# Both expert choices added straight into x by VectorE, with the row statistics on ScalarE

## The chip, the cores and the metric

The kernel runs on one core of one Trainium2 chip. The metric is the device time of one launch, in microseconds. The median of three runs of the kernel before is 1236.55 us (1234.94 to 1244.65). The engines have short names in the profile: PE is TensorE, DVE is VectorE, ACT is ScalarE, POOL is GpSimd, SP is SyncE, which here issues most of the transfers.

## The reference, cut to what matters

x has 4096 tokens of 256 numbers. A feed-forward block, an attention block and a second feed-forward block follow one another:

```python
x = x + 0.5 * ffn(layernorm(x))
x = x + attn(layernorm(x))
x = x + 0.5 * ffn(layernorm(x))
```

A feed-forward block is a shared part plus a mixture of experts, in which each token takes two of eight experts:

```python
probs = softmax(x @ w_router.T)
expert_weight, expert_idx = top_k(probs, 2)
expert_weight /= sum(expert_weight)
inter = square(relu(binned @ w1.T)); outb = inter @ w2.T
moe_out = zeros.at[sorted_tok].add(outb * sorted_w)
sh = square(relu(x @ ws1.T)); shared_out = sh @ ws2.T
return shared_out + moe_out
```

So each token ends up with x + 0.5 shared + g0 y0 + g1 y1, where y0 and y1 are its rows from its two experts and the gates g0 and g1 hold the factor 0.5. What the change touches is that last sum, and the mean and variance of the new x that the layer norm of the attention block needs.

## The kernel before, in words

x stays in SBUF for the whole launch as `x_all`, 32 tiles of 128 tokens by 256. The program is three blocks with a barrier of all engines between them: the first feed-forward block (`f1`, up to 376 us), the attention block, and the second feed-forward block (`f2`, from 896 us). Both feed-forward blocks are one function, `ffn`; `store` is true in the second alone.

`ffn` works through 8 groups of 4 tiles. It routes the tokens, copies their rows to the experts' places in DRAM (`slots_x`), runs the shared part of groups 0 to 5 meanwhile, then runs 36 steps of expert work, whose result rows GpSimd scatters to `slots_y` in DRAM. The shared part of groups 6 (`EARLY`) and 7 is kept for the end, to lie beside the last stage, in which the rows come back.

That last stage is what the change is about. It has 16 parts `u` of 2 tiles. For each part:

- SP issues two loads of 256 KB, the rows of either choice, from `slots_y` into one of four buffers (`YS`; two lie in `y_low`, two in `wide`). Load `u` waits until part `u - 4` has been added to x (`c_added`). In `f2`, SP also issues a store of two finished parts (512 KB) behind every second load, eight in all, in the same queue.
- ACT, `scale(u)` (L797): multiplies the first choice by its gate in place, two instructions of 128x256.
- DVE, `mix(u)` (L1036): adds the second choice times its gate to that, two instructions of 128x256.
- POOL, `sum_up(u)` (L1198): adds the result to x, one instruction of 128x512, once the shared part has been added there (`out_added`).
- DVE, `moments(u)` (L1043), in `f1` alone: `bn_stats` of the two new tiles of x.

Nothing sets the order but the text: each engine's instructions run in the order in which they are written, and each waits for its semaphores. Between the parts stand, for the shared part of group 7 and its four blocks `f`: the relu and the copy of ACT (L729, L733), the square of DVE (L920), the rest of POOL (L1192) and the matmuls of PE (L529, L542). `add(q)` (L930) adds the shared part to x. In `f1`, a chain of 26 small DVE instructions (L169 to L198), each waiting for the one before, makes mean, inverse root and shift from the statistics, and then the barrier ends the block. Attention has statistics of another kind for its own output: `mean(i)` and `spread(i)` on ACT (L1615, L1622), each an ACTIVATE with an accumulator that a second instruction reads, and the short `rsqrt_squares` behind them.

Of the kernel before, what the change touches and what calls it, by code (L numbers as in the profile page):

```python
# [11 lines left out]
ALU = mybir.AluOpType  # L12
# [11 lines left out]
GT = 4  # L24
# [140 lines left out]
def rsqrt_rows(ch, v, k, tmp):  # L165

    st = k["st"][:, :].rearrange("p (n s) -> p n s", s=6)
    var, t = tmp[:, 0:TILES], tmp[:, TILES:2 * TILES]
    ch.link(v.tensor_tensor(t, st[:, :, 1], st[:, :, 4], ALU.subtract))  # L169
    ch.link(v.tensor_tensor(t, t, t, ALU.mult))  # L170
    ch.link(v.tensor_tensor(var, st[:, :, 2], st[:, :, 5], ALU.add))
    ch.link(v.tensor_scalar(var, var, 1.0 / D, EPS, ALU.mult, ALU.add))
    ch.link(v.scalar_tensor_tensor(var, t, 0.25, var, ALU.mult, ALU.add))
    ch.link(v.tensor_tensor(t, st[:, :, 1], st[:, :, 4], ALU.add))
    ch.link(v.tensor_scalar(k["mean"][:, :], t, 0.5, None, ALU.mult))
    inverse_root(ch, v, k, tmp)
# [139 lines left out]
def ffn(nc, a, k, sem, sb, ph, store):  # L316
# [23 lines left out]
    with ExitStack() as c:  # L340
# [48 lines left out]
        raw_in, split_hi, split_lo = s("raw_in"), s("split_hi"), s("split_lo")  # L389
        mem_in, conv_in, q_in, theta_in, wo_in = (s(n + "_in") for n in ("mem", "conv", "q", "theta", "wo"))  # L390
        fold_done, fold_hi, q_folded, q_hi = s("fold_done"), s("fold_hi"), s("q_folded"), s("q_hi")
        c_scaled, c_mixed, c_added, stored = s("c_scaled"), s("c_mixed"), s("c_added"), s("stored")

        def xn(m, i):
            at = ring(m) * XW2 + i * RW
# [59 lines left out]
        def y_rows(u):  # L455
            b, width = u % YS, TOP * PART * D
            ap = y_low[:, b * width:(b + 1) * width] if b < YS // 2 else wide[:, XW2 + (b - YS // 2) * width:XW2 + (b - YS // 2 + 1) * width]
            return ap.rearrange("p (j n d) -> p j n d", j=TOP, n=PART)
# [7 lines left out]
        with nc.Block() as block:  # L466
# [224 lines left out]
            def _(act):  # L691
# [96 lines left out]

                def scale(u):
                    act.wait_ge(y_in[u % YS], 16 * TOP * (u // YS + 1))
                    if u == 0:
                        act.wait_ge(gate_ready, 1)
                    for i in range(PART):
                        y = y_rows(u)[:, 0, i, :]
                        act.activation(y, y, ACT.Copy, scale=gate[:, u * PART + i:u * PART + i + 1]).then_inc(c_scaled, 1)  # L797

                normal(0)
                high(0)  # L800
# [64 lines left out]
                        high_hidden(EARLY, f - 1)  # L865
                high_hidden(EARLY, FSB - 1)
                high(GROUPS + 1)
                for u in range(FSB):
                    scale(u)
                for f in range(FSB):  # L870
                    relu(GROUPS - 1, f)
                    if f:
                        high_hidden(GROUPS - 1, f - 1)
                    scale(FSB + f)
                high_hidden(GROUPS - 1, FSB - 1)
                for u in range(2 * FSB, PARTS_Y):
                    scale(u)

            @block.vector
            def _(v):  # L880
# [148 lines left out]


                def mix(u):
                    for i in range(PART):
                        v.wait_ge(c_scaled, PART * u + i + 1)
                        y0, y1 = (y_rows(u)[:, j, i, :] for j in range(TOP))
                        at = TILES + u * PART + i
                        v.scalar_tensor_tensor(y0, y1, gate[:, at:at + 1], y0, ALU.mult, ALU.add).then_inc(c_mixed, 1)  # L1036

                def moments(u):
                    if store:
                        return  # L1040
                    v.wait_ge(c_added, u + 1)
                    for i in range(u * PART, (u + 1) * PART):
                        ins = v.bn_stats(k["st"][:, 6 * i:6 * i + 6], k["x"][:, i * D:(i + 1) * D])  # L1043
                    return ins

                def normal(m):
                    G = PREP[m] * GT
# [95 lines left out]
                add(EARLY)  # L1143
                mix(2)
                mix(3)
                moments(0)
                moments(1)
                for f in range(FSB):
                    square(GROUPS - 1, f)
                    mix(FSB + f)  # L1150
                    moments(2 + f)
                for u in range(2 * FSB, PARTS_Y):
                    mix(u)
                    moments(u - 2)
                    if u == 2 * FSB + 1:
                        add(GROUPS - 1)
                moments(PARTS_Y - 2)
                last = moments(PARTS_Y - 1)
                if not store:
                    ch.link(last)  # L1160
                    rsqrt_rows(ch, v, k, root)

            @block.gpsimd
            def _(g):
# [26 lines left out]
                    g.wait_ge(hh_ready, q * FSB + f + 1)  # L1191
                    g.tensor_tensor(hl[f][:, :], h[f][:, :], hh[f][:, :].bitcast(F32), ALU.subtract).then_inc(hl_ready, 1)  # L1192

                def sum_up(u):
                    g.wait_ge(c_mixed, PART * (u + 1))
                    g.wait_ge(out_added, 2 * (u * PART // GT + 1))
                    xs = k["x"][:, u * PART * D:(u + 1) * PART * D].rearrange("p (n d) -> p n d", n=PART)
                    g.tensor_tensor(xs, xs, y_rows(u)[:, 0, :, :], ALU.add).then_inc(c_added, 1)  # L1198

                for f in range(FSB):  # L1200
                    rest(EARLY, f)
                for u in range(FSB):
                    sum_up(u)
                for f in range(FSB):
                    rest(GROUPS - 1, f)
                    sum_up(FSB + f)
                for u in range(2 * FSB, PARTS_Y):
                    sum_up(u)

            def keep_shared(sp):  # L1210

# [743 lines left out]
```

## Time and profile before

| | |
|---|---|
| median of 3 runs | 1236.55 us |
| lowest and highest | 1234.94, 1244.65 us |
| the profiled execution, its own time | 1236.17 us |
| its span, from the first instruction to the last | 1234.4 us |
| DVE busy | 912.8 us (74%) |
| ACT busy | 735.1 us (60%) |
| POOL busy | 758.6 us (61%) |
| last stage of `f1`: first `mix` to the end of the statistics' chain | 331.49 to 375.74 us |
| last stage of `f2`: first `mix` to the last sum | 1189.19 to 1226.04 us |

The busy shares are means over three blocks with different limits and say little about one stage. The two last stages are 44 and 37 us of the span, and the rest of the program is the same in both kernels. In a row of the timeline the first number is the start, the second the time taken; where instructions of one kind are merged (x2, x4), the time is from the first's start to the last's end. The time of one instruction overlaps the next one's a little, so the distance from start to start is what an instruction costs its engine.

### The profile page before, as it was taken

What the parts mean: (1) busy time and instruction counts of PE and PEld (TensorE: products, weight loads), DVE (VectorE), ACT (ScalarE), POOL (GpSimd) and SP (SyncE); (2) the same over time, 40 slices, a digit from 0 to 9 for tenths busy, and PEclk for the clock granted to TensorE, in tenths of its full rate; (3) what the DMA queues carried; (4) which work ended last, traced back from release to release, by engine and by line L of the source; (5) the groups of instructions that cost most, each with busy time, mean ns of one, the idle gap of its engine ahead of it and who ended that gap; (6) DMA issues with size and microseconds to landing.
All of it is one profiled execution on the core that took longest, in us unless ns stands there. A gap on an engine that the chain in (4) does not pass through costs nothing. (4 is left out here: it accounts for less than half of the span.)

```text
span 1234.4 us, 20695 instructions
## 1 busy us (share of the span) xinstructions
PE 1010.8 (82%) x5784; PEld 799.4 (65%) x5784; DVE 912.8 (74%) x1786; ACT 735.1 (60%) x1318; POOL 758.6 (61%) x656
## 2 busy tenths in 40 slices
PE   0789978999735699998999999987568996999971
PEld 0578868999624555555565565643257886999961
DVE  5557865786592499999998989899855786666565
ACT  1345534655642787787877878778234553555562
POOL 4346513554662598887979797988335651555575
PEclk9889979999977999999999999999878997999996
DMA  5612254443450000000000000000062224444266
GB/s 172 248 65 91 71 168 157 139 139 112 148 168 3 3 2 4 2 5 2 4 2 4 2 4 2 2 2 2 1 239 74 95 72 115 146 143 137 98 204 230
DMA packets 80890, 101.09 MB, mean 82 GB/s; under 512 B 17680, under 2 KB 69136, under 8 KB 80656
## 3 DMA queue, kind: packets, MB, share of 16 engines
q1 hardware_dynamic: 66880, 63.94, 17.0%
q0 software_dynamic: 13056, 35.80, 8.0%
q8 instruction: 54, 0.88, 0.3%
q14 instruction: 52, 0.43, 0.1%
q10 hardware_dynamic: 848, 0.04, 0.0%
HBM read 54.30 MB, written 44.45 MB: 80 GB/s over the span
## 5 line engine op out<-in xcount | busy, mean ns | idle before, releaser
L1802 POOL TENSOR_TENSOR at_feat<-at_feat,at_p 128x1024 f32<-128x1024 f32 x132 | 251.0, 1906 | 55.6 <-DVE at_p L1745 34.2
L1398 PE MATMUL at_psS<-at_feat,at_tri 128*128 128x512 f32 x528 | 248.1, 596 | 10.3 <-DVE at_prod L1664 9.4
L1664 DVE TENSOR_TENSOR at_prod<-at_psS,at_qs 128x1024 f32<-128x1024 f32 x132 | 160.3, 1214 | 26.7 <-PE at_psS L1398 26.6
L1680 DVE TENSOR_REDUCE at_y<-at_prod 128x64 f32<-128x1024 f32 x132 | 159.7, 1209 | 0.2
L1398 PEld LDWEIGHTS at_psS<-at_feat,at_tri 128*128 128x128 f32 x528 | 94.2, 189 | 89.7 <-issue 86.9
L1812 POOL TENSOR_TENSOR at_turns<-at_kvs,theta_turns 128x1024 f32<-128x1024 f32 x66 | 130.4, 1977 | 9.0 <-ACT at_kvs L1551 9.0
L1186 POOL DMA_INDIRECT slots_y<-f1wide,f1index x72 | 69.2, 961 | 96.9 <-DVE f1index L973 47.4
L1186 POOL DMA_INDIRECT slots_y<-f2wide,f2index x72 | 69.9, 971 | 90.4 <-ACT f2wide L769 51.0
L1420 PE MATMUL at_psW<-wchi,at_xh 128*128 128x288 f32 x264 | 87.7, 332 | 40.0 <-ACT at_qs L1513 37.3
L1520 ACT ACTIVATE at_psA<-at_turns 128x512 f32<-128x512 f32 x132 | 78.9, 598 | 55.0 <-DVE at_turns L1672 54.9
L1178 POOL DMA_INDIRECT slots_x<-f1wide,f1slot x64 | 65.1, 1018 | 59.8 <-DVE f1slot L914 25.7
L1178 POOL DMA_INDIRECT slots_x<-f2wide,f2slot x64 | 65.8, 1028 | 56.7 <-DVE f2slot L914 25.8
L1672 DVE SCALAR_TENSOR_TENSOR at_turns<-at_psA,at_turns 128x512 f32<-128x512 f32 x132 | 89.9, 681 | 12.3 <-ACT at_psA L1520 12.3
L1420 PEld LDWEIGHTS at_psW<-wchi,at_xh 128*128 128x128 f32 x264 | 51.0, 193 | 64.9 <-issue 62.4
L1420 PE MATMUL at_psW<-wchi,at_xl 128*128 128x288 f32 x264 | 79.3, 300 | 0.0
L1420 PE MATMUL at_psW<-wclo,at_xh 128*128 128x288 f32 x264 | 79.0, 299 | 0.0
L1540 ACT ACTIVATE at_feat<-at_feat,half_pi 128x1024 f32<-128x1024 f32 x66 | 75.1, 1138 | 0.0
L1527 ACT ACTIVATE at_feat<-at_turns 128x1024 f32<-128x1024 f32 x66 | 69.4, 1052 | 0.0
L1533 ACT ACTIVATE at_feat<-at_turns 128x1024 f32<-128x1024 f32 x66 | 69.2, 1048 | 0.0
L563 PE MATMUL f1psU<-f1w1hi,f1xhl 128*128 x288 | 51.6, 303 | 2.5 <-ACT f1xhl L744 2.2
L1420 PEld LDWEIGHTS at_psW<-wchi,at_xl 128*128 128x128 f32 x264 | 51.1, 194 | 1.3 <-issue 0.7
L563 PE MATMUL f2psU<-f2w1hi,f2xhl 128*128 x288 | 50.7, 299 | 0.7 <-issue 0.5
(414 smaller groups left out, 2954.4 us busy)
## 6 DMA issues: line engine op xcount, KB each, us to landing
f1wide<-slots_x SPq DMA_DIRECT2D x72, 129.0 KB
f2wide<-slots_x SPq DMA_DIRECT2D x72, 129.0 KB
x_all<-in_x SPq DMA_DIRECT2D x8, 512.0 KB, 9.1
expert_raw<-in_w1t SPq DMA_DIRECT2D x8, 512.0 KB, 7.4
expert_raw<-in_w2t SPq DMA_DIRECT2D x8, 512.0 KB, 10.2
f1y_low<-slots_y SPq DMA_DIRECT2D x16, 256.0 KB, 3.2
f1wide<-slots_y SPq DMA_DIRECT2D x16, 256.0 KB, 3.5
f2y_low<-slots_y SPq DMA_DIRECT2D x16, 256.0 KB, 4.1
```

Of the source, the lines that this page charges most:

```text
L563: ins = pe.matmul(dst[:, i * D:(i + 1) * D], left[:, quarter(cb, i)], right, start=(n == 0), stop=(n == 11))
L1178: g.indirect_dma_start(out=a["slots_x"][:, :], out_offset=bass.IndirectOffsetOnAxis(ap=slot[:, at:at + 1], axis=0), in_=wide[:, src:src + ...
L1186: g.indirect_dma_start(out=a["slots_y"][:, :], out_offset=bass.IndirectOffsetOnAxis(ap=index[:, at:at + 1], axis=0), in_=e_result(e % 2)[: ...
L1398: ins = pe.matmul(psS[j % 2][:, i * GN:(i + 1) * GN], tri1[:, :], feat[n % 2][:, j * PCOLS + i * GN:j * PCOLS + (i + 1) * GN], start=True, ...
L1420: ins = pe.matmul(psW[:, 0:MEM], xp[g % 2][:, at:at + P], k["wc" + wp][:, (cb * TAPS + j) * MEM:(cb * TAPS + j + 1) * MEM], start=(i == 0) ...
L1520: act.activation(psA[:, :], turns[m % 2][:, j * GN:(j + 1) * GN], ACT.Copy, bias=MAGIC).then_inc(whole_ready, 1)
L1540: act.activation(half_view(m, h, 0), half_view(m, h, 0), ACT.Sin, scale=-TWO_PI, bias=k["halfpi"][:, 0:1]).then_inc(feat_ready, 1)
L1664: v.tensor_tensor(shape(prod[j][:, :]), shape(psS[j % 2][:, :]), q.unsqueeze(2).to_broadcast([P, 2, REP, HM]), ALU.mult).then_inc(prod_don ...
L1672: v.scalar_tensor_tensor(t, psA[:, :], -MAGIC, t, ALU.add, ALU.subtract).then_inc(frac_ready, 1)
L1680: v.tensor_reduce(y[n % 2][:, j * HM:(j + 1) * HM], prod[j][:, :].rearrange("p (c g m) -> p g c m", c=2, m=M), AX.XY, ALU.add).then_inc(su ...
L1802: g.tensor_tensor(f, f, w, ALU.mult).then_inc(v_ready, 1)
L1812: g.tensor_tensor(shape(turns[m % 2][:, cols]), kvs[:, at:at + KH // 2].unsqueeze(2).to_broadcast([P, KH // 2, M]), shape(k["theta"][:, co ...
```

## The change

`mix(u)` on DVE now does the whole sum: for either choice, x becomes x plus the choice's rows times its gate, one instruction of 128x256 for a tile and a choice, so four for a part. It waits for the part's loads and for the shared part itself, and the second choice of a tile waits for its first (`c_first`). ACT's `scale` and POOL's `sum_up` are gone. `moments` is gone from DVE; ACT's `statistics(u)` takes its place in `f1`, in the form that attention has: per tile an ACTIVATE with -1/256 as scale, whose accumulator gives the mean with its sign turned, and an ACTIVATE with Square and that mean as bias, whose accumulator gives the sum of squares. Both write their other output to PSUM (`psL`, `psR`), where nobody reads it. `rsqrt_squares` replaces `rsqrt_rows`: 21 chained instructions for 26.

```diff
-                def scale(u):
-                    act.wait_ge(y_in[u % YS], 16 * TOP * (u // YS + 1))
-                    if u == 0:
-                        act.wait_ge(gate_ready, 1)
-                    for i in range(PART):
-                        y = y_rows(u)[:, 0, i, :]
-                        act.activation(y, y, ACT.Copy, scale=gate[:, u * PART + i:u * PART + i + 1]).then_inc(c_scaled, 1)
+                def statistics(u):
+
+
+                    if store:
+                        return
+                    act.wait_ge(c_added, u + 1)
+                    tiles = range(u * PART, (u + 1) * PART)
+                    for i in tiles:
+                        need(act, squares_ready, i - 1)
+                        act.activation(psH[i % 2][:, 0:D], k["x"][:, i * D:(i + 1) * D], ACT.Copy, scale=-1.0 / D,
+                                       accum_out=k["st"][:, i:i + 1]).then_inc(mean_ready, 1)
+                    for i in tiles:
+                        act.wait_ge(mean_ready, i + 1)
+                        act.activation(psH[i % 2][:, 0:D], k["x"][:, i * D:(i + 1) * D], ACT.Square, bias=k["st"][:, i:i + 1],
+                                       accum_out=k["st"][:, TILES + i:TILES + i + 1]).then_inc(squares_ready, 1)
...
                 def mix(u):
-                    for i in range(PART):
-                        v.wait_ge(c_scaled, PART * u + i + 1)
-                        y0, y1 = (y_rows(u)[:, j, i, :] for j in range(TOP))
-                        at = TILES + u * PART + i
-                        v.scalar_tensor_tensor(y0, y1, gate[:, at:at + 1], y0, ALU.mult, ALU.add).then_inc(c_mixed, 1)
-
-                def moments(u):
-                    if store:
-                        return
-                    v.wait_ge(c_added, u + 1)
-                    for i in range(u * PART, (u + 1) * PART):
-                        ins = v.bn_stats(k["st"][:, 6 * i:6 * i + 6], k["x"][:, i * D:(i + 1) * D])
-                    return ins
+                    v.wait_ge(y_in[u % YS], 16 * TOP * (u // YS + 1))
+                    v.wait_ge(out_added, 2 * (u * PART // GT + 1))
+                    for j in range(TOP):
+                        for i in range(PART):
+                            t = u * PART + i
+                            xs, at = k["x"][:, t * D:(t + 1) * D], j * TILES + t
+                            if j:
+                                v.wait_ge(c_first, t + 1)
+                            ins = v.scalar_tensor_tensor(xs, y_rows(u)[:, j, i, :], gate[:, at:at + 1], xs, ALU.mult, ALU.add)
+                            if j == 0:
+                                ins.then_inc(c_first, 1)
+                    ins.then_inc(c_added, 1)
...
-                if not store:
-                    ch.link(last)
-                    rsqrt_rows(ch, v, k, root)
+                if not store:
+                    v.wait_ge(squares_ready, TILES)
+                    rsqrt_squares(ch, v, k, root, k["st"][:, 0:TILES], k["st"][:, TILES:2 * TILES])
...
-                def sum_up(u):
-                    g.wait_ge(c_mixed, PART * (u + 1))
-                    g.wait_ge(out_added, 2 * (u * PART // GT + 1))
-                    xs = k["x"][:, u * PART * D:(u + 1) * PART * D].rearrange("p (n d) -> p n d", n=PART)
-                    g.tensor_tensor(xs, xs, y_rows(u)[:, 0, :, :], ALU.add).then_inc(c_added, 1)
```

Where the instructions stand now is seen best in their order. First ACT, in the last stage of `f1`, from the first relu of group 7 on. Before (L797 is `scale`, L729 the relu of block `f`, L733 its copy):

```order
L729 ACTIVATE f1h<-f1psU 128x512
L797 ACTIVATE f1y_low<-f1y_low,f1gate 128x256 x2
L729 ACTIVATE f1h<-f1psU 128x512
L733 ACTIVATE f1hh<-f1h 128x512
L797 ACTIVATE f1y_low<-f1y_low,f1gate 128x256 x2
L729 ACTIVATE f1h<-f1psU 128x512
L733 ACTIVATE f1hh<-f1h 128x512
```

And with the change (L801 gives the mean, L805 the squares, L730 and L734 are relu and copy):

```order
L730 ACTIVATE f1h<-f1psU 128x512
L801 ACTIVATE f1psL,bn_all<-x_all 128x256
L801 ACTIVATE f1psR,bn_all<-x_all 128x256
L805 ACTIVATE f1psL,bn_all<-x_all,bn_all 128x256
L805 ACTIVATE f1psR,bn_all<-x_all,bn_all 128x256
L730 ACTIVATE f1h<-f1psU 128x512
L734 ACTIVATE f1hh<-f1h 128x512
```

Where two scalings stood between two relus, four activations with accumulators now stand, of parts 0, 1 and so on; the scalings of parts 0 to 3 ahead of the first relu are gone with nothing in their place.

Next DVE, in the same stage, from the first `mix` on. Before (L1036 is `mix`, L1043 `moments`, L930 `add`, L920 the square):

```order
L1036 SCALAR_TENSOR_TENSOR f1y_low<-f1y_low,f1gate 128x256 x4
L930 SCALAR_TENSOR_TENSOR x_all<-f1psO,x_all 128x512 x2
L1036 SCALAR_TENSOR_TENSOR f1wide<-f1wide,f1gate 128x256 x4
L1043 BN_STATS bn_all<-x_all 128x6 x4
L920 SCALAR_TENSOR_TENSOR f1h<-f1psU,f1h 128x512
L1036 SCALAR_TENSOR_TENSOR f1y_low<-f1y_low,f1gate 128x256 x2
L1043 BN_STATS bn_all<-x_all 128x6 x2
```

And with the change (L1047 is the new `mix`, L937 `add`, L927 the square):

```order
L1047 SCALAR_TENSOR_TENSOR x_all<-f1y_low,f1gate,x_all 128x256 x8
L937 SCALAR_TENSOR_TENSOR x_all<-f1psO,x_all 128x512 x2
L1047 SCALAR_TENSOR_TENSOR x_all<-f1wide,f1gate,x_all 128x256 x8
L927 SCALAR_TENSOR_TENSOR f1h<-f1psU,f1h 128x512
L1047 SCALAR_TENSOR_TENSOR x_all<-f1y_low,f1gate,x_all 128x256 x4
```

Each `mix` has twice its instructions, `moments` is gone, and the squares and `add` stand at the same places among the parts. In `f2` DVE has the same order, with no `moments` before.

## Rows read from the trace of the kernel before

**Rows 1.** The page: span, and busy time of each engine with its share.

```profile
span 1234.4 us, 20695 instructions
PE 1010.8 (82%) x5784; PEld 799.4 (65%) x5784; DVE 912.8 (74%) x1786; ACT 735.1 (60%) x1318; POOL 758.6 (61%) x656
```

**Rows 2.** Timeline of DVE, end of f1: start, time, instruction [idle before, releaser].

```profile
331.49 2.71 DVE L1036 SCALAR_TENSOR_TENSOR f1y_low<-f1y_low,f1gate 128x256 f32<-128x256 f32 x4
334.12 1.28 DVE L930 SCALAR_TENSOR_TENSOR x_all<-f1psO,x_all 128x512 f32<-128x512 f32 x2
...
339.29 0.67 DVE L920 SCALAR_TENSOR_TENSOR f1h<-f1psU,f1h 128x512 f32<-128x512 f32 x1
...
367.68 2.21 DVE L1043 BATCH_NORM_STATS2 bn_all<-x_all 128x6 f32<-128x256 f32 x6
369.92 0.21 DVE L169 TENSOR_TENSOR f1root<-bn_all 128x32 f32<-128x32 f32 x1
...
375.55 0.19 DVE L198 SCALAR_TENSOR_TENSOR shift_all<-mean_all,rstd_all 128x32 f32<-128x32 f32 x1
```

**Rows 3.** Timeline of POOL and then of DVE, last stage of f2.

```profile
1224.78 1.26 POOL L1198 TENSOR_TENSOR x_all<-x_all,f2wide 128x512 f32<-128x512 f32 x1 [0.76 <-DVE f2wide L1036]
...
1189.19 2.70 DVE L1036 SCALAR_TENSOR_TENSOR f2y_low<-f2y_low,f2gate 128x256 f32<-128x256 f32 x4
...
1202.41 2.55 DVE L1036 SCALAR_TENSOR_TENSOR f2wide<-f2wide,f2gate 128x256 f32<-128x256 f32 x2
...
1217.64 0.88 DVE L1036 SCALAR_TENSOR_TENSOR f2y_low<-f2y_low,f2gate 128x256 f32<-128x256 f32 x2 [2.17 <-ACT f2y_low L797]
```

**Rows 4.** Waits of SP's queue, last stage of f2: total, times, longest.

```profile
SPq L1281 <- POOL x_all L1198: 16.9, 11, 5.8
```

**Rows 5.** Timeline of ACT in attention: both kinds of statistics and what follows them.

```profile
647.86 0.49 ACT L1622 ACTIVATE at_seen<-x_all,at_below 128x256 f32<-128x256 f32 x1
648.26 0.19 ACT L1622 ACTIVATION_READ_ACCUMULATOR at_seen<-x_all,at_below 128x1 f32 x1
648.35 0.58 ACT L1560 ACTIVATE at_xn<-x_all,shift_all,rstd_all 128x256 f32<-128x256 f32 x1
...
652.81 0.40 ACT L1615 ACTIVATE at_seen<-x_all 128x256 f32<-128x256 f32 x1
653.12 0.18 ACT L1615 ACTIVATION_READ_ACCUMULATOR at_seen<-x_all 128x1 f32 x1
653.21 0.36 ACT L1587 ACTIVATE at_yT<-at_psV 128x254 f32<-128x254 f32 x1
```

**Rows 6.** Timeline of ACT, last stage of f1.

```profile
335.71 0.60 ACT L729 ACTIVATE f1h<-f1psU 128x512 f32<-128x512 f32 x1 [1.38 <-PE f1psU L529]
...
342.57 0.60 ACT L729 ACTIVATE f1h<-f1psU 128x512 f32<-128x512 f32 x1 [1.14 <-PE f1psU L529]
...
344.73 0.60 ACT L729 ACTIVATE f1h<-f1psU 128x512 f32<-128x512 f32 x1 [0.25 <-PE f1psU L529]
345.22 0.62 ACT L733 ACTIVATE f1hh<-f1h 128x512 fp32r<-128x512 f32 x1
345.74 0.90 ACT L797 ACTIVATE f1wide<-f1wide,f1gate 128x256 f32<-128x256 f32 x2
```

**Rows 7.** Timeline of ACT, last stage of f2: the last scaling.

```profile
1222.69 0.91 ACT L797 ACTIVATE f2wide<-f2wide,f2gate 128x256 f32<-128x256 f32 x2 [0.52 <-DMA f2wide<-slots_y]
```

**Rows 8.** Windows of f2's last stage: length, busy times, clock, DMA share, GB/s.

```profile
1191.00:1197.00 6.00, 4.27 (x23) 3.34 (x22) 6.00 (x9) 3.47 (x7) 4.52 (x4) 1.00 0.60 190
1197.00:1203.00 6.00, 4.57 (x28) 3.76 (x27) 6.00 (x7) 3.91 (x9) 5.28 (x5) 1.00 1.01 337
...
1209.00:1215.00 6.00, 0.55 (x5) 0.34 (x3) 6.00 (x9) 1.82 (x5) 4.52 (x4) 0.96 0.76 218
1215.00:1221.00 6.00, 0.00 (x0) 0.00 (x0) 2.88 (x5) 1.81 (x4) 3.09 (x4) 0.50 1.08 371
```

**Rows 9.** The loads' line L1281: from issue to landing.

```profile
DMA to landing us min/median/max: 2.5/3.7/5.8
```

More of the change, by code:

```diff
@@ L391, in ffn @@
         fold_done, fold_hi, q_folded, q_hi = s("fold_done"), s("fold_hi"), s("q_folded"), s("q_hi")
-        c_scaled, c_mixed, c_added, stored = s("c_scaled"), s("c_mixed"), s("c_added"), s("stored")
+        c_first, c_added, stored = s("c_first"), s("c_added"), s("stored")
+        mean_ready, squares_ready = s("mean_ready"), s("squares_ready")
         def xn(m, i):
@@ L867, in _ @@
                 high(GROUPS + 1)
-                for u in range(FSB):
-                    scale(u)
                 for f in range(FSB):
@@ L873, in _ @@
                         high_hidden(GROUPS - 1, f - 1)
-                    scale(FSB + f)
+                    statistics(f)
                 high_hidden(GROUPS - 1, FSB - 1)
-                for u in range(2 * FSB, PARTS_Y):
-                    scale(u)
+                for u in range(FSB, PARTS_Y):
+                    statistics(u)
             @block.vector
@@ L1145, in _ @@
                 mix(3)
-                moments(0)
-                moments(1)
                 for f in range(FSB):
@@ L1150, in _ @@
                     mix(FSB + f)
-                    moments(2 + f)
                 for u in range(2 * FSB, PARTS_Y):
                     mix(u)
-                    moments(u - 2)
                     if u == 2 * FSB + 1:
                         add(GROUPS - 1)
-                moments(PARTS_Y - 2)
-                last = moments(PARTS_Y - 1)
                 if not store:
-                    ch.link(last)
-                    rsqrt_rows(ch, v, k, root)
+                    v.wait_ge(squares_ready, TILES)
+                    rsqrt_squares(ch, v, k, root, k["st"][:, 0:TILES], k["st"][:, TILES:2 * TILES])
             @block.gpsimd
@@ L1192, in rest @@
                     g.tensor_tensor(hl[f][:, :], h[f][:, :], hh[f][:, :].bitcast(F32), ALU.subtract).then_inc(hl_ready, 1)
-                def sum_up(u):
-                    g.wait_ge(c_mixed, PART * (u + 1))
-                    g.wait_ge(out_added, 2 * (u * PART // GT + 1))
-                    xs = k["x"][:, u * PART * D:(u + 1) * PART * D].rearrange("p (n d) -> p n d", n=PART)
-                    g.tensor_tensor(xs, xs, y_rows(u)[:, 0, :, :], ALU.add).then_inc(c_added, 1)
[L1200 to L1208, printed above, removed]
+                for q in range(EARLY, GROUPS):
+                    for f in range(FSB):
+                        rest(q, f)
             def keep_shared(sp):
```

## The prediction

> **What bounds the kernel.** I read the page's busy times first [rows 1]: no engine is full, and the change touches two stretches of 44 and 37 us, so the shares settle nothing. What settles them is the timeline of each engine in those two stretches.
>
> In the last stage of f1 DVE is the bound. From the first mix at 331.49 it works without a gap to the last bn_stats at 367.68 + 2.21 = 369.89 [rows 2]; then comes the chained root, which starts at 369.92 and whose last instruction starts at 375.55 [rows 2]. ACT and POOL have air.
>
> In the last stage of f2 no engine is. Load u waits for the sum of part u - 4, and SP spent 16.9 us in 11 waits for POOL's sum [rows 4]; behind the wait come the landing (3.7 us median [rows 9]), scaling, mixing and summing. But the transfers themselves are close to full: in the windows the DMA share is 1.01 at 337 GB/s, then 0.76 at 218, then 1.08 at 371 [rows 8]. So a shorter loop wins only what is left idle there.
>
> Two things in the rows are to be seen before the sum. Two mixes of DVE take 0.88 us where POOL is idle, but 2.55 us where it sums [rows 3]: an instruction of DVE with two SBUF inputs stands still while POOL reads SBUF. And an activation with accumulator costs ACT less than its two records say: the mean starts at 652.81 and the next instruction at 653.21, so 0.40 us; the squares start at 647.86, the next at 648.35, so 0.49 us [rows 5].
>
> **The change, f1.** DVE: a mix costs 0.40 us from start to start (0.88 for two, the last of them 0.48 long [rows 3]), so a part of four costs 1.60. The second choice's wait for the first falls behind the other tile's instruction and costs nothing; if it were not covered, it would cost some 0.1 us each. From 331.49: four parts 6.4 and add 1.2 give 339.09 at the first square (339.29 before [rows 2]); the remaining twelve parts 19.2, four squares 2.4 and add 1.2 end near 362, seven and more us before the old 369.89. With the waits for relus some tenths more. DVE ceases to be the bound.
>
> ACT takes its place. A part's statistics cost 2 x (0.40 + 0.49) = 1.78 us [rows 5], more than the mix's 1.60, and they stand in one queue with four relus (0.49 each from start to start) and four copies (0.52) [rows 6]. Step by step: first relu at 335.71 as before, since PE sets it [rows 6]; statistics 0 and second relu to 338.5; then the copy waits for the square, 339.09 + 0.68, so 1.3 us idle; copy and statistics 1 to 342.1; the third relu came 2.6 us after the first square's end (339.96 to 342.57 [rows 2, 6]), now at 342.4; with copy and statistics 2, 345.2; the fourth relu's matmuls are done by then (344.73 before [rows 6]); relu, copy, statistics 3, copy end at 348.5. Twelve parts remain: 12 x 1.78 = 21.4, so 369.9, and 0.1 for the last accumulator. **ACT ends at 370.0, DVE's statistics before at 369.9: nothing is won there.** The root chain is 5 of its 26 instructions shorter at (375.55 - 369.92) / 25 = 0.225 us each [rows 2], 1.1 us. Term of f1: **-1.0 us**. On PE, the relus of blocks 2 and 3 move by under half a us, and add(7), on which the mixes of parts 14 and 15 wait, comes about when DVE gets there: hidden, since ACT is four parts behind DVE.
>
> Bounds of f1. What the trace doesn't show is a row of such activations behind one another, each reading what the one before it left. Above: if the readings are not hidden at all, a tile costs 0.40 + 0.19 + 0.49 + 0.19 = 1.27 us by the records [rows 5], 0.38 more for 32 tiles, 12.2, less the 1.6 idle: f1 +9.6. Below: if the tile costs 0.1 less than 0.89, 3 us less, -4. I take 0.89, from the very rows of the operation. The outputs go to PSUM here and to SBUF there. A relu that reads PSUM takes 0.60 us and a copy that reads SBUF 0.62 [rows 6]; that is the source and not the target, but the nearest row, and for so little I give PSUM nothing. The Trainium skill (ScalarE: Activation LUTs, Step-by-step: what each stage is for) says that ScalarE writes to PSUM at lower latency than to SBUF; by it f1 would move toward its lower bound, which no row here shows.
>
> **The change, f2.** There are no statistics, so DVE has 64 mixes for 32, and ACT and POOL nearly nothing. DVE alone, without a wait, would need 16 x 1.60 + two adds 2.4 + four squares 2.4 = 30.4 us from 1189.19, to 1219.6, where the last sum ended at 1224.78 + 1.26 = 1226.04 [rows 3]: 6.4 us less. But loads 4 to 15 can't be faster than the transfers. The first sum ends at 1190.8. From there to the landing of load 15, twelve parts of 0.524 MB and five stores of 0.524 MB (those ahead of it in SP's queue) pass, 8.9 MB. Full share moved 337 / 1.01 = 334 and 371 / 1.08 = 343 GB/s [rows 8]; at 335, 26.6 us. With 2.7 us more for start and receipt, an estimate from the least time to landing, 2.5 [rows 9], it lands near 1220.1. Before, load 15 landed at 1222.69 at the latest, when the last scaling began [rows 7]. From landing to sum it took 1226.04 - 1222.69 = 3.35 us; now four mixes, 1.6. So the last sum is at **1221.7, -4.3 us**. The last store and the end of the program follow as before, 8.4 us (1234.4 - 1226.04). The store before it has 3 us to pass, at 1.6 for its bytes, and doesn't delay it. The squares of group 7 come 1 us later than before at first (1197.4), and so do PE's matmuls; they are covered, since the parts that need add(7) come 10 us later.
>
> The SBUF — State Buffer page of the Trainium skill (SBUF: two separate sides) puts HBM at about 358 GB/s for a core, under its 435 for the SBUF side. By 358 for 335 load 15 would land 1.7 us earlier and the sum would be -6.0 for f2. The rows with full share, 334 and 343, speak for the lower rate.
>
> **Sum.** The profiled execution took 1236.17 us, 0.38 less than the median of 1236.55. 1236.2 - 1.0 - 4.3 = 1230.9; I say **1231**, own range 1229 to 1233.5, chance 0.58.
>
> **The rivals.**
> - A, slower: the statistics bind on ACT at more than 0.89 us for a tile. Place: the twelve parts after the last copy. It decides from (1.0 + 4.3) / 32 = 0.17 us more for a tile, at 1.06: then all of f2's gain is gone. With nothing hidden: 1236.2 + 9.6 - 4.3 = 1241.5. For it: records of 1.27; against: the start-to-start distances, and that square 0 follows mean 1, not mean 0. Chance 0.15, times 1234 to 1242.
> - B: f2 stays bound by its loop, with gaps as before, and gives only what is cut from the last landing on, 3.35 - 1.6 = 1.7 us: 1236.2 - 1.0 - 1.7 = 1233.5. For it: landings of up to 5.8 us [rows 9] and stores ahead of loads in SP's queue; against: the loop loses the scaling and the 1.26 us sum. Chance 0.15, 1233.5 to 1234.5.
> - C: both lower bounds: statistics at 0.8, and transfers that allow DVE's 1219.6: 1236.2 - 4 - 6.4 = 1225.8. Chance 0.12, 1225.8 to 1229.
>
> Range: **1227 to 1240**; it leaves out A's upper tip and C's end, and takes in the 1 or 2 us by which medians of this kernel differ. A measurement can tell 1%, 12.4 us, from no change; all cases lie within it but for tails: faster 0.03, same 0.94, slower 0.03.
>
> **What would show it.** Right: mixes of 0.40 us from start to start in both stages; in f1 ACT without a gap from some 348 us, its last accumulator near 370, DVE waiting there for 7 us; in f2 no wait of SP for POOL, DVE waiting for loads, a DMA share near 1 to about 1219, the last sum near 1221.7. Wrong: DVE's first long wait in f1 other than for ACT's squares; a tile's statistics not 0.89 us; a last landing in f2 no earlier than 1222.7; or a gap in attention that is not there now, since nothing in it is changed.

## The result, and the profile after

The changed kernel takes 1231.09 us (median of 14 runs, 1227.98 to 1234.28); in the same rounds the kernel before takes 1238.16 (14 runs, 1234.94 to 1244.65). The ratio is 0.9938, with a 95% interval of 0.9921 to 0.9955: 7.7 us less, with 5.6 to 9.8 in the interval. The ratio is taken from all the runs and isn't the quotient of the two medians, which lie 7.1 us apart; where a time below is called so much less or more than before, it is by the ratio. The forecast was 1231 us, and 5.3 less than before. The total is close; two of its terms are not, and they cancel in part.

The page of the changed kernel, span and busy times, beside [rows 1]:

```profile
span 1227.2 us, 20765 instructions
PE 1013.6 (83%) x5784; PEld 801.7 (65%) x5784; DVE 909.3 (74%) x1813; ACT 736.6 (60%) x1382; POOL 718.2 (59%) x624
```

POOL is busy 40 us less, DVE and ACT as before to within 4 us: the busy times don't tell where 7 us went.

The timeline of DVE in the last stage of f1, beside [rows 2]:

```profile
327.99 3.25 DVE L1047 SCALAR_TENSOR_TENSOR x_all<-f1y_low,f1gate,x_all 128x256 f32<-128x256 f32 x8
331.15 1.28 DVE L937 SCALAR_TENSOR_TENSOR x_all<-f1psO,x_all 128x512 f32<-128x512 f32 x2
...
336.11 1.66 DVE L1047 SCALAR_TENSOR_TENSOR x_all<-f1y_low,f1gate,x_all 128x256 f32<-128x256 f32 x4
...
338.30 3.13 DVE L1047 SCALAR_TENSOR_TENSOR x_all<-f1y_low,f1gate,x_all 128x256 f32<-128x256 f32 x4
...
358.45 3.25 DVE L1047 SCALAR_TENSOR_TENSOR x_all<-f1wide,f1gate,x_all 128x256 f32<-128x256 f32 x8
367.31 0.18 DVE L183 TENSOR_SCALAR f1root<-bn_all 128x32 f32<-128x32 f32 x1 [5.61 <-ACT f1psR L805]
...
371.74 0.19 DVE L198 SCALAR_TENSOR_TENSOR shift_all<-mean_all,rstd_all 128x32 f32<-128x32 f32 x1
```

DVE is done with its mixes at 361.70 and waits 5.61 us for the last squares of ACT: ACT is the bound now, as forecast. A part of four mixes takes 1.66 us, but one takes 3.13, and the next two 2.69 and 2.67: beside these POOL runs its subtractions for the shared part of group 7 (`rest`, L1192), which the change left on it. From the first mix to the end of the root chain it is 371.93 - 327.99 = 43.94 us, and was 375.74 - 331.49 = 44.25.

The timeline of ACT there, one part's statistics and the start of the next:

```profile
356.49 0.37 ACT L801 ACTIVATE f1psL<-x_all 128x256 f32<-128x256 f32 x1
356.80 0.19 ACT L801 ACTIVATION_READ_ACCUMULATOR f1psL<-x_all 128x1 f32 x1
356.89 0.37 ACT L801 ACTIVATE f1psR<-x_all 128x256 f32<-128x256 f32 x1
...
357.29 0.47 ACT L805 ACTIVATE f1psL<-x_all,bn_all 128x256 f32<-128x256 f32 x1
...
357.78 0.46 ACT L805 ACTIVATE f1psR<-x_all,bn_all 128x256 f32<-128x256 f32 x1
...
358.27 0.37 ACT L801 ACTIVATE f1psL<-x_all 128x256 f32<-128x256 f32 x1
```

358.27 - 356.49 = 1.78 us for a part, 0.40 for a mean and 0.49 for the squares, as read off [rows 5].

In f2, the timeline of DVE, beside [rows 3]:

```profile
1188.34 3.25 DVE L1047 SCALAR_TENSOR_TENSOR x_all<-f2y_low,f2gate,x_all 128x256 f32<-128x256 f32 x8
...
1198.65 2.09 DVE L1047 SCALAR_TENSOR_TENSOR x_all<-f2y_low,f2gate,x_all 128x256 f32<-128x256 f32 x4
...
1201.26 3.14 DVE L1047 SCALAR_TENSOR_TENSOR x_all<-f2wide,f2gate,x_all 128x256 f32<-128x256 f32 x4
...
1204.93 2.66 DVE L1047 SCALAR_TENSOR_TENSOR x_all<-f2wide,f2gate,x_all 128x256 f32<-128x256 f32 x4
...
1219.68 3.26 DVE L1047 SCALAR_TENSOR_TENSOR x_all<-f2wide,f2gate,x_all 128x256 f32<-128x256 f32 x8 [1.38 <-DMA f2wide<-slots_y]
```

The last sum is at 1222.94, 34.60 us after the first mix, where it was 36.85: 2.25 us less. Three parts are held up by 0.4, 1.5 and 1.0 us, and DVE waits for a load once, 1.38 us. Two of POOL's subtractions lie across the part that starts at 1201.26:

```profile
1200.39 1.51 POOL L1192 TENSOR_TENSOR f2hl<-f2h,f2hh 128x512 fp32r<-128x512 f32 x1 [1.12 <-ACT f2hh L734]
1202.55 1.58 POOL L1192 TENSOR_TENSOR f2hl<-f2h,f2hh 128x512 fp32r<-128x512 f32 x1 [0.65 <-ACT f2hh L734]
```

In the windows of this stage (length, busy of PE, its weight loads, DVE, ACT, POOL, clock, DMA share, GB/s), beside [rows 8]:

```profile
1196.00:1202.00 6.00, 5.30 (x20) 4.19 (x21) 6.00 (x12) 2.39 (x5) 3.48 (x2) 0.72 1.06 348
1202.00:1208.00 6.00, 4.36 (x35) 4.01 (x34) 6.00 (x11) 1.10 (x2) 3.14 (x2) 1.00 0.93 316
1208.00:1214.00 6.00, 1.14 (x10) 0.93 (x8) 6.00 (x15) 0.00 (x0) 0.00 (x0) 1.00 0.89 273
1214.00:1220.00 6.00, 0.00 (x0) 0.00 (x0) 4.62 (x12) 0.00 (x0) 0.00 (x0) 0.52 1.04 355
```

The transfers are nearly full in all four and DVE in three of the four (6.00 of 6.00). SP's queue still waits for a sum before most of its loads, as long as in [rows 4], now for DVE (total, times, longest):

```profile
SPq L1269 <- DVE x_all L1047: 16.9, 10, 7.0
```

So most loads are issued when DVE lets them.

What the prediction had not seen is the end. From the last sum to the end of the span it was 1234.4 - 1226.04 = 8.36 us, and is 1227.2 - 1222.94 = 4.26. The records of the block's end in the kernel before (line L466; time min/median/max in ns, first and last start in us, so f1's and f2's):

```profile
L466 SPq DRAIN  x2: 13/44/74, 362.5 to 1229.2; - x2
L466 POOLq DRAIN  x2: 8571/8576/8580, 367.8 to 1224.7; - x2
L466 DVEq DRAIN  x2: 17/564/1110, 376.0 to 1223.6; - x2
L466 SPq EVENT_SEMAPHORE  x2: 17/17/17, 376.5 to 1233.5; - x2
```

and in the changed kernel:

```profile
L467 POOLq DRAIN  x2: 8871/8874/8878, 345.9 to 1205.7; - x2
L467 SPq DRAIN  x2: 13/44/74, 356.8 to 1226.1; - x2
L467 DVEq DRAIN  x2: 17/404/790, 372.2 to 1222.2; - x2
L467 SPq EVENT_SEMAPHORE  x2: 17/17/17, 372.4 to 1226.3; - x2
```

At the end of a block each engine drains, and then all meet. SP, with the last store landed, was ready at 1229.2 in the kernel before; POOL's drain began with its last sum at 1224.7 and lasted 8.57 us, to 1233.3, and the barrier opened at 1233.5. In the changed kernel POOL's last instruction is the subtraction at 1205.7, its drain is over at 1214.6, and the barrier opens at 1226.3, right behind SP. In f1 POOL's drain came last as well, by little: it ended at 367.8 + 8.6 = 376.4, DVE was ready at 376.0. So by the traces f1's stage gives 0.3 us (0.7 with what follows it, 377.62 - 331.49 against 373.42 - 327.99), f2's mixes 2.25 and the end 4.1: 6.7 to 7.0 in all.

The rest of the program's text is the same in both and its times still differ: 327.99 for 331.49 us up to f1's first mix, and 816.4 for 813.4 from the root chain to f2's first mix, differences of opposite sign that nearly cancel.

### The profile page after: what moved, and what is told of

Its sections match the earlier page's. It is cut to its first block and busy times, and to the rows that moved or that the text cites. A ratio compares the mean times of both kernels' runs of the same rounds, so it can differ in the third digit from the quotient of the medians.

```text
span 1227.2 us, 20765 instructions
## 1 busy us (share of the span) xinstructions
PE 1013.6 (83%) x5784; PEld 801.7 (65%) x5784; DVE 909.3 (74%) x1813; ACT 736.6 (60%) x1382; POOL 718.2 (59%) x624
```

## The experiments

Three theories stood to be tested. **Theory 1**: POOL's drain set the end of f2, and is worth 4 us. **Theory 2**: in f2 DVE binds and not the transfers, and it is held up by POOL's subtractions. **Theory 3**: ACT binds f1 with 0.89 us for a tile, so the parts of the change don't add up one by one. The ratio is always to the kernel before on the same chip, the interval at 95%.

### e1: the last two sums of f2 on DVE, nothing else

```diff
                 for u in range(2 * FSB, PARTS_Y):
                     mix(u)
+                    if store and u >= PARTS_Y - 2:
+                        sum_late(u)
...
-                for u in range(2 * FSB, PARTS_Y):
+                for u in range(2 * FSB, PARTS_Y - 2 if store else PARTS_Y):
                     sum_up(u)
```

`sum_late` is `sum_up` written for DVE, with a wait for the sum before; it stands behind the mix of its part.

> The kernel before, with one part of the change alone: in f2 the sums of the last two parts (14 and 15) are done by DVE and not by POOL; all else as before. Theory 1: the end of the kernel before is set by POOL, whose drain at the end of f2 runs 8.57 us from the start of its last sum (1224.74 to 1233.3), while the last store has landed at 1229.1. With its last sum two parts earlier (1220.6), the drain ends at 1229.2 and the store sets the end: the span ends some 3.5 to 4.6 us after the last sum and not 8.4, 4 to 5 us less than before in all. Rival: the drain only reports a wait that is there anyway (the store, the barrier), and the last sum on DVE gives what one sum costs, 0.6 us less.

Measured: 1232.69 us, ratio 0.9972 (0.9954 to 0.9991), 3.5 us less. The last sum is now an instruction of DVE:

```profile
1228.37 0.69 DVE L1043 TENSOR_TENSOR x_all<-x_all,f2wide 128x512 f32<-128x512 f32 x1
```

It ends at 1229.06 and the span at 1233.4, so 4.3 us later, as in the changed kernel, and not 8.4. The records of the block's end (line L466 again):

```profile
L466 SPq DRAIN  x2: 13/44/74, 364.1 to 1232.3; - x2
L466 POOLq DRAIN  x2: 8569/8573/8577, 369.4 to 1223.7; - x2
L466 SPq EVENT_SEMAPHORE  x2: 17/17/17, 378.2 to 1232.4; - x2
```

POOL's drain (1223.7 + 8.6 = 1232.3) and SP's come out together now, so the store is as late as the drain. From the first mix of f2 to the barrier it is 1232.4 - 1192.39 = 40.0 us, and was 1233.5 - 1189.19 = 44.3. A move of two sums, 2.5 us of POOL's work, takes 4.3 us off the stage and 3.5 off the time (4 to 5 were expected). The rival's 0.6 is outside the interval (1.1 to 5.7).

### e2: the changed kernel with one tiny instruction of POOL at the end of f2

```diff
                     for f in range(FSB):
                         rest(q, f)
+                if store:
+                    g.wait_ge(c_added, PARTS_Y)
+                    g.tensor_scalar(zrow[:, 0:8], zrow[:, 0:8], 1.0, None, ALU.mult)
```

> The changed kernel with one tiny instruction of POOL (128x8) at the end of f2, behind the last sum of DVE. Theory 1: POOL's drain takes 7.3 us from the end of its last instruction, whatever that is, and the end of the program goes from 4.3 us after the last sum back to about 8.7: 4.4 us more than the changed kernel, so 2.5 to 3.5 less than before. Rival: the drain is long only behind a large sum (128x512), or is no cost: the time stays that of the changed kernel within 1 us.

Measured: 1234.1 us, ratio 0.9974 (0.9956 to 0.9992), 3.2 us less than before (2.5 to 3.5 were expected), where the changed kernel had 7.7 less in its own rounds. The last mix ends at 1224.76 and the span at 1233.5, 8.7 us later; it was 4.26. The instruction, and the records of the block's end:

```profile
1224.85 0.24 POOL L1199 TENSOR_SCALAR f2zrow<-f2zrow 128x8 f32<-128x8 f32 x1 [15.20 <-DVE x_all L1047]
```

```profile
L467 POOLq DRAIN  x2: 7546/8214/8882, 348.5 to 1224.8; - x2
L467 SPq DRAIN  x2: 13/44/74, 359.3 to 1228.0; - x2
L467 SPq EVENT_SEMAPHORE  x2: 17/17/17, 374.9 to 1232.5; - x2
```

The drain takes 7.55 us behind an instruction of 0.24 us, 8.57 behind one of 1.26 us, 8.87 behind one of 1.56: it begins with the last instruction and lasts some 7.3 us beyond it in all three. Theory 1 holds from both sides: taking the late POOL work away gives the 4 us, putting one tiny instruction back costs them.

### e3: the subtractions of group 7 on DVE

```diff
                     square(GROUPS - 1, f)
                     mix(FSB + f)
+                    rest(GROUPS - 1, f)
...
-                for q in range(EARLY, GROUPS):
-                    for f in range(FSB):
-                        rest(q, f)
+                for f in range(FSB):
+                    rest(EARLY, f)
```

> The changed kernel with the four subtractions of group 7 (rest) on DVE and not on POOL, in both feed-forward blocks, so that POOL reads nothing while DVE mixes. Theory 2: in the changed kernel four mixes in each stage stand still while POOL subtracts, 3.0 us in f2 and 3.6 in f1 beyond 1.66 for a part of four, which the prediction left out. Here all parts take 1.6 to 1.66, against 4 x 0.6 us for the subtractions: DVE's work is 0.6 to 1.2 us less. In f1 ACT binds and nothing changes; in f2 the last sum moves by -0.6 us if DVE binds. Rival, transfers bind in f2: 0 within 0.3 us. Either way the time is the changed kernel's within 1 us; what tells is where DVE waits for loads in f2 (1.4 us in the changed kernel).

Measured: 1227.03 us, ratio 0.9917 (0.989 to 0.9943), 10.3 less than before, so more than the expected 1 us away from the changed kernel's 7.7 (on another chip). The timeline of DVE in f2:

```profile
1198.39 0.68 DVE L931 TENSOR_TENSOR f2hl<-f2h,f2hh 128x512 fp32r<-128x512 f32 x1
...
1199.59 1.66 DVE L1047 SCALAR_TENSOR_TENSOR x_all<-f2wide,f2gate,x_all 128x256 f32<-128x256 f32 x4
...
1215.61 3.25 DVE L1047 SCALAR_TENSOR_TENSOR x_all<-f2wide,f2gate,x_all 128x256 f32<-128x256 f32 x8 [0.28 <-DMA f2wide<-slots_y]
```

Every part takes 1.66 us, a subtraction 0.60 from start to start, and DVE waits 0.28 us for a load. From the first to the last mix it is 1218.86 - 1185.89 = 32.97 us, 1.6 less than in the changed kernel, more than the 0.6 expected. Of this 0.5 is DVE's own work: stage less wait for loads is 34.60 - 1.38 = 33.2 us there and 32.97 - 0.28 = 32.7 here, since the mixes lose 2.9 us of standing and DVE gains 2.4 us of subtractions. The other 1.1 us is a shorter wait for loads, and it isn't shown that the edit shortens it. Where POOL subtracts, four traces of f2 (the changed kernel twice, e2, e4) wait 0.88 to 2.37 us; where DVE does (e3 twice, e7, e8 twice), five traces wait 0.28 to 2.17.

In f1 it is 43.53 for 43.94. This isn't shown to be the edit's either: in the first trace of the changed kernel ACT's last copy of group 7 waited 0.80 us for a square behind a held-up mix, but a second trace of the same kernel has no such wait and takes 43.53 too. On one chip with the changed kernel (last experiment) e3 was 1.9 us ahead by the medians and 1.0 by the ratios.

### e4: bn_stats back on DVE

```diff
+                    moments(2 + f)
                 for u in range(2 * FSB, PARTS_Y):
                     mix(u)
+                    moments(u - 2)
...
-                    v.wait_ge(squares_ready, TILES)
-                    rsqrt_squares(ch, v, k, root, k["st"][:, 0:TILES], k["st"][:, TILES:2 * TILES])
+                    ch.link(last)
+                    rsqrt_rows(ch, v, k, root)
```

> The changed kernel with the statistics of f1 left where they were: bn_stats on DVE and the root chain of 26 instructions, no statistics on ACT. Theory 1 of f1: DVE's first mix to last takes 33.7 us in the changed kernel, and 32 bn_stats of 0.37 us put 11.8 us on top, with ACT free; the chain starts 45.5 us after the first mix where it started after 39.3 in the changed kernel, and is 1.1 longer: 7.3 us more than the changed kernel, so about as long as before. Rival: DVE's waits for loads take up the bn_stats, and it costs 3 us or less.

Measured: 1236.94 us, ratio 0.9988 (0.9967 to 1.001), so level with the kernel before (1.5 less, with 1 in the interval) and about 6 us more than the changed kernel by the two ratios. f1's stage takes 383.13 - 332.54 = 50.59 us, 6.65 more than the changed kernel's 43.94; 7.3 were expected. The `bn_stats` aren't hidden in DVE's waits.

### e5: the statistics on ACT, without the new sums

```diff
                 for u in range(2 * FSB, PARTS_Y):
                     scale(u)
+                    statistics(u - FSB)
+                for u in range(PARTS_Y - FSB, PARTS_Y):
+                    statistics(u)
...
                     mix(u)
-                    moments(u - 2)
```

> The kernel before, with the other part of the change alone: the statistics of f1 on ACT and the short root chain; scaling stays on ACT, the sums on POOL. Theory 3: ACT binds f1. It has 32 scalings of 0.40 us (12.8), 32 tiles of statistics of 0.89 us (28.5), four relus and four copies (4.1), and idles where it waits for POOL's sums and loads; from DVE's first mix to the root chain some 47 us and not 38, plus 4.6 for the chain: f1 is 6 to 9 us longer than before, so the statistics on ACT pay only together with the dropped scaling. Rival: DVE was the bound of f1 and is relieved of 11.8 us of bn_stats, f1 gets shorter, down to where POOL's drain of 8.6 us from its last sum ends the block: 0 to 2 us less than before.

Measured: 1243.77 us, ratio 1.0045 (1.0023 to 1.0066), 5.6 us slower than before. The root chain on DVE begins so:

```profile
377.10 0.18 DVE L183 TENSOR_SCALAR f1root<-bn_all 128x32 f32<-128x32 f32 x1 [8.41 <-ACT f1psR L813]
```

377.10 - 329.47 = 47.6 us after the first mix (47 expected), after 8.41 us of waiting for ACT. f1's stage takes 52.26 us, 8.0 more than before (6 to 9 expected).

With e4 this makes a square of four for f1's stage, first mix to end of the chain: 44.25 with neither, 50.59 with the new sums alone, 52.26 with the statistics alone, 43.94 with both. Either half alone is 6 to 8 us worse; both together are level. That is theory 3: the work of the stage is moved round between DVE and ACT, and neither half fits on its engine unless the other half leaves it.

### e6: one store for eight

```diff
-                    if store and u >= YS and u % 2:
+                    if store and u == PARTS_Y + YS - 1:
```

> The changed kernel without seven of the eight stores of f2: only that of the last two parts is left, so most of the output is never written. Theory 2: in f2 DVE is the bound (mixes, squares, add, and 3 us blocked by POOL's subtractions), and the transfers cost only the 1.4 us of its one wait for a load: the last sum comes 1.4 us sooner, 34.6 to 33.2 us after the first mix, and the end follows 3.5 to 4.3 us later. Rival, the prediction's own step: the transfers set the last sum, 3.7 MB less of them in the way are 11 us at 335 GB/s, and the last sum comes when DVE alone allows it by that reckoning, 30.4 us after the first mix: 4.2 us sooner.

Measured: 1227.76 us, ratio 0.9913 (0.9891 to 0.9936), 10.8 less than before. f2 from first to last mix: 1222.85 - 1189.58 = 33.27 us, 1.33 less than the first trace of the changed kernel and 2.3 less than its second; 1.4 were expected by theory 2, 4.2 by the prediction's reckoning. DVE has no wait left for a load, though POOL's subtractions still hold it up:

```profile
1202.51 3.30 DVE L1047 SCALAR_TENSOR_TENSOR x_all<-f2wide,f2gate,x_all 128x256 f32<-128x256 f32 x4
...
1219.61 3.24 DVE L1047 SCALAR_TENSOR_TENSOR x_all<-f2wide,f2gate,x_all 128x256 f32<-128x256 f32 x8
```

3.7 MB of transfers were in the way, 11 us at 335 GB/s, and cost 1.3 to 2.3. So in the changed kernel DVE's work makes 33.2 us of f2's stage, and the transfers add the 1.4 to 2.4 us by which its last load is late. How long the transfers alone would take, with DVE out of the way, no run shows.

### e7 and e8: toward a better kernel

e7 is e3 with the statistics of the last four tiles of f1 as bn_stats on DVE, which waits for ACT there anyway, and six small instructions that turn them into ACT's form:

```diff
-                for u in range(FSB, PARTS_Y):
+                for u in range(FSB, PARTS_Y - 2):
                     statistics(u)
...
+                    for i in range(FEW):
+                        last = v.bn_stats(few[:, 6 * i:6 * i + 6], k["x"][:, (at + i) * D:(at + i + 1) * D])
+                    ch.link(last)
...
+                    ch.link(v.scalar_tensor_tensor(squares, t, 0.25 * D, squares, ALU.mult, ALU.add))
-                    v.wait_ge(squares_ready, TILES)
+                    v.wait_ge(squares_ready, TILES - FEW)
```

> The kernel with the subtractions of group 7 on DVE (e3), and the statistics of the last four tiles of f1 on DVE: four bn_stats and six small instructions that bring them into ACT's form. Theory 3: ACT binds f1 at 0.89 us for a tile; four tiles fewer end it 3.6 us sooner, at 35.3 us after the first mix and not 38.9, and DVE, free from 32.6 on, needs 1.5 + 1.2 for its part: f1 is 3.3 to 3.6 us shorter than in e3, and the time is 13 to 14 us less than before. Rival: the root chain waits for DVE's own part, which adds its 2.7 us, and it is 2 us or less.

Measured: 1222.41 us, ratio 0.9866 (0.9846 to 0.9886), 16.6 less than before; 13 to 14 were expected. f1's stage: 367.63 - 327.58 = 40.05, 3.48 less than e3, as expected. The timeline of DVE there:

```profile
360.23 1.41 DVE L1166 BATCH_NORM_STATS2 bn_all<-x_all 128x6 f32<-128x256 f32 x4
...
362.29 0.16 DVE L1176 SCALAR_TENSOR_TENSOR bn_all<-f1root,bn_all 128x4 f32<-128x4 f32 x1
363.00 0.18 DVE L183 TENSOR_SCALAR f1root<-bn_all 128x32 f32<-128x32 f32 x1 [0.55 <-ACT f1psR L805]
```

The wait for ACT is down from 5.61 us in the changed kernel (6.30 in e3) to 0.55, and both engines end together. The total gained more than the stage, which the last experiment looks at.

e8 is e7 with the last store in two:

```diff
-                        sp.wait_ge(c_added, w + 2)
+                        for lo, hi in (((w, w + 1), (w + 1, w + 2)) if w == PARTS_Y - 2 else ((w, w + 2),)):
+                            sp.wait_ge(c_added, hi)
```

> As e7, with the last store of f2 (512 KB, two parts) issued as two of 256 KB, the first of them one part sooner. Theory 1: after the drain is out of the way, the last store sets the end, 4.3 us after the last sum; half of its bytes go 1.6 us sooner, and the end comes 0.3 to 0.8 us sooner than in e7. Rival: a store's time to landing is latency and not bytes, and nothing changes (within 0.2 us in the distance from last sum to end).

Measured: 1221.87 us, ratio 0.9854 (0.9834 to 0.9875). From the last mix to the end: 1224.1 - 1220.57 = 3.53 us, against 1219.8 - 1215.47 = 4.33 in e7: 0.8 less by the traces, and a second trace of e8 has 3.50. In time the two are level within their intervals.

### The changed kernel, e3 and e8 on one chip

> The changed kernel itself, on one chip with the next two, so that they can be compared with one another. Theories 1 to 3 add up from the stages: f1 0.3 to 0.6 us shorter than before, f2's mixes 2.3, its end 4.1, in all 6.7 to 7.0 us less than before. The rest of the program is the same and only scatters, by some 3 us between executions, either way; from f1's last stage to f2's first mix it took 811.6 us before and 814.9 after in the first pair of traces. Rival: the change makes that middle 3 us longer, and a second trace shows 814 to 815 again.

> e3 again, beside the changed kernel: from the stages (f1 43.5 us from first mix to end of the root chain, f2 33.0 from first to last mix) 1.6 to 2.0 us less than the changed kernel. Rival: the 2.6 us by which it was ahead across two chips is the chips' difference, and it is level within 0.5 us.

> e8 again (subtractions on DVE, four tiles' statistics on DVE, last store split), beside the changed kernel: from the stages f1 is 40.05 us, 3.9 less than in the changed kernel, f2's mixes 0 to 1.6 less, the end 0.8 less: 5 to 6.5 us less than the changed kernel, 12 to 13.5 less than before. Rival: the 16 us under the kernel before that were measured were real, and some 3 us come from a place that the stages don't show.

| | median | ratio to before, interval | f1: first mix to chain's end | f2: first to last mix | last mix to end |
|---|---|---|---|---|---|
| before (trace of the first section) | | | 44.25 | 36.85 to the last sum | 8.36 |
| changed | 1229.31 | 0.9929 (0.9907 to 0.995) | 43.53 | 35.55 | 4.29 |
| e3 again | 1227.37 | 0.9921 (0.9894 to 0.9949) | 43.53 | 33.66 | 4.27 |
| e8 again | 1222.70 | 0.9886 (0.9857 to 0.9914) | 40.05 | 34.16 | 3.50 |

In this round the kernel before took 1239.48. By the ratios the changed kernel is 8.8 us under it (6 to 12). By the medians, e3 is 1.9 us under the changed kernel and e8 6.6 us; by the ratios it is 1.0 and 5.3. The stages give 1.9 for e3, and for e8 3.5 + 1.4 + 0.8 = 5.7, each from one trace. So e7's extra was probably scatter for the larger part, and e8 is the best version found: 14 us (11 to 18) under the kernel before in this round. One expectation for the changed kernel failed: f2 gained 1.3 us in this trace and not 2.3, because DVE waited 2.37 us for its last load and not 1.38.

What the stages don't hold stays open. From the chain's end to f2's first mix, code that is the same in all kernels took 813.1 to 816.4 us in 13 traces. The rival in the expectation for the changed kernel, that the change makes this middle some 3 us longer, came out as it said: from the start of the attention block to f2's first mix its second trace took 814.4 us, after 814.9 in the first and 811.6 in the kernel before. e2, the same program up to there, took 814.8. Against it stands e6, also the same up to f2's last stage, with 812.2. So the traces don't decide, and the kernel before has only one.

One place where the middle differs can be seen, the transposes ahead of f2's last stage. Changed kernel, then e6, timeline of PE:

```profile
1173.61 1.91 PE L481 MATMUL f2psT<-ident,f2wide 128*128 128x128 f32 x8
```

```profile
1176.90 1.03 PE L481 MATMUL f2psT<-ident,f2wide 128*128 128x128 f32 x8
```

In the first the granted clock was 0.50 (the lower level, 1.2 GHz), in the second 1.00 (2.4 GHz), and from the last expert's relu to the first mix it is 22.2 us and not 20.0. In both PE had idled for 2.0 us a little earlier and then worked without a gap for over 1.5 us. But this doesn't explain the middle: e3 has the shortest one, 813.1 us, and its transposes take 1.91 us as well:

```profile
1172.59 1.91 PE L481 MATMUL f2psT<-ident,f2wide 128*128 128x128 f32 x8
```

Why the clock falls there in one execution and not in another was not tried.

## Why the prediction was right or wrong

- **Mixes at 0.40 us, a part at 1.60**: right where POOL is still (a part starts 1.58 us after the one before it). The second choice's wait for the first cost nothing.
- **DVE's end in f1 "near 362"**, 30.5 us after the first mix: it was 33.7 (32.9 in the second trace). The term left out is POOL's four subtractions, which stayed when its sums went. The prediction itself read from [rows 3] that a mix stands still while POOL reads, and did not apply it to what POOL still does. In f1 ACT, which ends later, covered nearly all of it.
- **ACT 1.78 us for a part and the bound of f1**: right to the hundredth. ACT's end was forecast 370.0 - 331.49 = 38.5 us after the first mix, and the root chain started after 39.3; ACT's last copy had waited 0.80 us for the held-up square, which is the difference. In the second trace, without that wait, it started after 38.9. Shorter chain, 1.1 us: right. The term of f1, -1.0 forecast, was -0.3 in the first trace (43.94) and -0.7 in the second (43.53). Rival A fell with the 0.89.
- **PSUM given nothing**: right for the engine's time. The records there are shorter than those in attention, which write to SBUF: 0.37 and 0.46 us against 0.40 and 0.49 [rows 5]. This agrees with what the Trainium skill (ScalarE: Activation LUTs, Step-by-step: what each stage is for) says of the latency. But the next instruction starts after the same 0.40 and 0.49, so f1 didn't move toward its lower bound. No run changes the target alone.
- **The last sum of f2, -4.3 us, set by the transfers**: a step that failed. It was -2.25 (-1.3 in the second trace). DVE alone needs 33.3 us (e6), not 30.4, of which 2.9 are the same subtractions, and so its work and not the transfers makes most of the stage. The prediction said of the stage before that no engine bounds it, though [rows 8] show DVE busy for 6.00 of 6.00 us in three of the four windows printed there. With the subtractions on DVE itself (e3) the stage takes 33.0 us; that this is near the 32.5 the transfers were forecast to allow is chance, since 32.7 of it is again DVE's work. Rival B had about the size (-1.7) for another reason.
- **"The last store and the end of the program follow as before, 8.4 us"**: the other step that failed, by 4.1 us the other way, and the largest term of the result. The 8.4 us are a difference of two rows, but no row shows that the store made them; the store and its barrier need 4.3 (SP is ready at 1229.2 in the kernel before), and POOL's drain covered that. The records of the block's end would have shown it.
- **The total**: -1.0 - 4.3 = -5.3 forecast; -0.3 - 2.25 - 4.1 = -6.7 by the first trace, -7.7 by the runs, with an interval (5.6 to 9.8) that holds the 6.7 and not quite the 5.3. The number came out nearer than its working deserved, and by luck: a gain of 2 us too many and one of 4.1 missed. That the time itself was met to 0.1 us (1231 for 1231.09) is luck too, since the forecast started from 1236.2 us and the kernel before took 1238.16 in the rounds of the result.

## What to carry to other kernels

Look at the records of a block's end, not only at the last busy instruction: an engine with a slow drain must finish its last work early, and moving its last two instructions off it can be worth more than their own time (here 3.5 to 4.3 us for 2.5). When an engine is relieved of part of its work, charge the rest of that work with the contention the rows show. Where two engines share a stage, two moves that are each bad alone can be level together, and a gain lies in the split that lets both engines end together (here four tiles of 32, worth 3.5 us). Before a difference of one or two us between traces is called an effect, look at a second trace of the same kernel: DVE's wait for its last load alone varied by 1.5 us.

## What the runs showed of the hardware

- GpSimd's drain at the end of a block lasts some 7.3 us beyond its last instruction, even if that is 128x8: records of 7.55, 8.57 and 8.87 us, which begin with that instruction. At the end of f2 DVE's record is 0.7 to 1.1 us and ACT's 0.7 to 1.0.
- An activation with accumulator costs its engine 0.40 us (Copy) and 0.49 (Square) for 128x256, the reading of the accumulator included, even where each waits for an earlier one's accumulator by semaphore.
- DVE's mix (two SBUF inputs) stands still while POOL reads SBUF: in f1 of the changed kernel one mix took 1.52 us, beside a subtraction of POOL (both lines below), where the shortest mix of the same part took 0.47. POOL's subtraction grows beside the mixes: 1.98 us in one record of the changed kernel's f2, against 1.30 alone. The Trainium skill (SBUF — State Buffer, SBUF: two separate sides) calls this an exclusive lock on a shared pair of ports; by that rule the loser waits for the whole instruction. The trace agrees: that mix is longer by 1.05 us and ends only after the subtraction has ended.

```profile
339.91 1.52 DVE L1047 SCALAR_TENSOR_TENSOR x_all<-f1y_low,f1gate,x_all 128x256 f32<-128x256 f32 x1
```

```profile
339.86 1.28 POOL L1192 TENSOR_TENSOR f1hl<-f1h,f1hh 128x512 fp32r<-128x512 f32 x1 [0.95 <-ACT f1hh L734]
```
